# One of three tap additions of a depthwise convolution given to GpSimd, and two patch loads asked for earlier

## The chip, the core and the metric

The kernel runs on one core of a Trainium2 chip. Its engines work side by side and meet only through semaphores: TensorE (PE) multiplies, VectorE (DVE), ScalarE (ACT) and GpSimd (POOL) work element by element, SyncE (SP) issues most of the transfers. Each engine takes its own instructions strictly in the order in which they were written; one that waits holds up all behind it. The metric is the time of one execution on the device in microseconds (us), the median of the runs.

## What is computed

The reference is a two-layer transformer over 32 samples of 69 tokens (37 image tokens made from 36 patches and a class token, and 32 text tokens), 256 wide. Layer 0 has an attention with 16 heads and a mixture of eight experts; layer 1 has an attention and a feed-forward part of two quantized products with a depthwise convolution of three taps between them:

```python
h = bit_linear(x, w1)                                   # 256 -> 1024
h = depthwise_conv1d(h.transpose(0, 2, 1), conv_w, conv_b)   # 3 taps over the tokens
h = jax.nn.silu(h.transpose(0, 2, 1))
return bit_linear(h, w2)                                # 1024 -> 256
```

The part around the change is the convolution and the silu behind it: for each of 1024 channels `y[t] = w0 h[t-1] + w1 h[t] + w2 h[t+1] + b`, and then `silu(y)`.

## The kernel before

The samples go in 16 pairs. Each layer is a software pipeline written out by hand: `steps(engine, ...)` calls a body for each step s, and the body names, in the engine's own order, what it does in that step for pair s, pair s-1, and so on (`live(s, lag, PAIRS)` is true where pair s-lag exists). All dependences are semaphores counted per pair. The run falls into the load and start, layer 0 (some 17.5 us a step), the experts (from 330 to 430 us) and layer 1 (from 430 us to the end).

**The convolution in layer 1.** Its work for one pair lies on 128 partitions x (8 channel groups x 2 samples x 69 tokens). In step s and for pair p = s-5, VectorE scales the hidden rows out of PSUM (`scale_hidden`), multiplies them by the left and the right tap's weight into two tiles `taps[0]` and `taps[1]` (`left_tap` L1225, `right_tap` L1231; in the profile the tiles of this buffer all go by the name w), ScalarE makes the middle tap with the bias (`middle_tap`, L821) into `yc`, and VectorE adds the two side taps to `yc` in place: `add_left` (L1237) and `add_right` (L1243), 128x1088 each. Then ScalarE takes `tanh` (L850), VectorE makes `(tanh + 1) * yc` (`gate_hidden`, L1250), and later in the pipeline `hidden_max` (L1256), `scale_gated` (L1262), `round_up`, `round_down` (L827, L834) and the product `ffn_out` (L1817).

**VectorE's order** in a step of layer 1 ends as follows (lag behind the step in brackets): row maxima and shifted scores of the attention (2), `add_left` (5), `x_unscale` (4, L1338), `add_right` (5), `x_scale` (4, two instructions, L1326), `x_diagonal` (4, L1344), `x_round` (4, L1333), `z_unscale` (6, L1372), `add_projected` (3, L1271), `gate_hidden` (5), `stats2` (3, L961), `shift_scores` (2, L947), `row_sums` (2, L985), `variance2` (3), `norm_heads` (2, L1304), `add_ffn` (6, L1279). Of these, `add_right`, `x_diagonal` and `gate_hidden` read two tensors of SBUF; `x_unscale`, `x_scale`, `x_round` and `z_unscale` are TENSOR_SCALAR instructions with one tensor of SBUF; `add_projected`, `shift_scores`, `norm_heads` and `add_ffn` read PSUM and at most one tensor of SBUF.

**GpSimd's order** in a step of layer 1: `gather_results` (two indirect transfers, L579), `spread_query` 0 (lag 1, a 128x560 product into the tile qbd, L497; it waits for ScalarE's `move_q`), `mix` (L588; it waits for ScalarE's `scale_results`, L843), `deviation2` (L505 to L512), `add_bias` (L596), `spread_query` 1, `deviation1`, `spread_query` 2 and 3.

**ScalarE's order** around the change: `move_pt_g` 1, `tanh`, `exp_scores` 2, `move_q` (L684), `scale_results` (L843), `move_quantized`.

**TensorE** multiplies `ffn_out` of lag 6 behind `attend` 0 and 1; it needs the PSUM bank that `add_projected` reads out. Later in its step, the spread of a scale (`spread_scale1`, L1753) needs the bank that `norm_heads` 0 of the same step reads out.

**The start.** SP's queue asks for the token weights, the patches of pairs 0 and 1, constants, the text of pairs 0 and 1, then the weights of the first attention, and only then, for each further pair n, the patches and the text, each behind a wait:

```python
for n in range(2, PAIRS):
    sp.wait_ge(patches_in, 16 * n)
    sp.wait_ge(text_in, 16 * n)
    load_patches(n)
    load_text(n)
```

TensorE's `embed(i)` (L1564) needs both pairs of i // 2; `embed(2)`, the first that needs pairs 2 and 3, stands in its order ahead of `turn_x(0)` (L1470), the first step of layer 0's attention.

Of the kernel before, what the change touches and what calls it, by code (L numbers as in the profile page):

```python
# [22 lines left out]
ALU = mybir.AluOpType  # L23
# [3 lines left out]
B, T, D = 32, 69, 256  # L27
IMG = 37
PAIRS = B // 2
# [55 lines left out]
def live(s, lag, n):  # L85

    return not isinstance(s, int) or 0 <= s - lag < n
# [16 lines left out]
def read_after(order, bank, stage, p):  # L104

    lag = dict(order[bank])[stage]
    return reads(p + lag, order[bank], stage, done=True)
# [7 lines left out]
def wait(eng, sem, value):  # L115

    if not isinstance(value, int) or value > 0:
        eng.wait_ge(sem, value)


def steps(eng, n, lags, body):


    for s in range(n + lags):
        body(s)
# [23 lines left out]
def program(nc, a, out):  # L149
    ctx = ExitStack()  # L150
    with ctx:
# [120 lines left out]
        hs, yc, z = cut(0), cut(1), cut(2)  # L272
# [98 lines left out]
        def _(sp):  # L371
            def load_patches(n):
                sp.dma_start(patch_v[:, bass.ds(n, 1), :, :], a["patches"][:, bass.ds(n, 1), :, :]).then_inc(patches_in, 16)
# [17 lines left out]
                sp.dma_start(dst[:], a[name]).then_inc(attn0_w_in, 16)  # L391
            sp.dma_start(v_bias[:], a["bv0"].partition_broadcast(T)).then_inc(attn0_w_in, 16)
            sp.dma_start(v_bias1[:], a["bv1"]).then_inc(attn0_w_in, 16)
            sp.wait_ge(clears_done, 6)
            sp.dma_start(wo0[0:DH, :], a["wo0"]).then_inc(attn0_w_in, 16)
            sp.dma_start(wo0[DH:DH + 1, :], a["bo0"].unsqueeze(0)).then_inc(attn0_w_in, 16)
# [3 lines left out]
            sp.dma_start(rows[ROWS:ROWS + 1, :], a["zero_row"]).then_inc(zero_row_in, 16)  # L400
            for n in range(2, PAIRS):

                sp.wait_ge(patches_in, 16 * n)
                sp.wait_ge(text_in, 16 * n)
                load_patches(n)
                load_text(n)

            def store_tokens(p):
# [68 lines left out]
        def _(pool):  # L477
# [97 lines left out]
            def gather_results(p):  # L575

                wait(pool, h_mixed, p)
                for b in range(2):
                    pool.indirect_dma_start(yg[:, b, :], None, results, bass.IndirectOffsetOnAxis(yrow_i[:, 2 * p + b:2 * p + b + 1], 0)  # L579
                                            ).then_inc(y_gathered, 16)  # L580
# [9 lines left out]
            def add_bias(p):  # L590
# [4 lines left out]
                hp = h[:, 2 * p:2 * p + 2, :]  # L595
                pool.tensor_tensor(hp, hp, o_bias1[:].unsqueeze(1).broadcast_to([T, 2, D]), ALU.add).then_inc(bias_added, 1)  # L596

            def body1(s):
                if live(s, 0, PAIRS):
                    gather_results(s)  # L600
                if live(s, 1, PAIRS):
                    spread_query(s - 1, 0)
                if live(s, 0, PAIRS):
                    mix(s)
                if live(s, 3, PAIRS):
                    deviation2(s - 3)
                if live(s, 2, PAIRS):
                    add_bias(s - 2)
                if live(s, 1, PAIRS):
                    spread_query(s - 1, 1)  # L610
                if live(s, 0, PAIRS):
                    deviation1(s)
                if live(s, 1, PAIRS):
                    spread_query(s - 1, 2)
                    spread_query(s - 1, 3)

            steps(pool, PAIRS, 3, body1)
            pool.wait_ge(gathered[0], 16 * ((TILES + 1) // 2))


        @block.scalar
        def _(act):
# [55 lines left out]
            def move_q(S, BK, p, L):  # L678
                act.wait_ge(S["q_made"], p + 1)
                wait(act, S["qbd_made"], UNITS * p)  # L680
                if L == 0 and p == 0:
                    act.wait_ge(attn0_w_in, 16 * 8)
                for m in range(KC):
                    ins = act.activation(qt[:, m, :, :].rearrange("p b t -> p (b t)"),  # L684
                                         banks["c"][:, m * 2 * TP:(m + 1) * 2 * TP],
                                         ACT.Identity, bias=qk_bias[:, L, 0, m:m + 1])
                ins.then_inc(BK["c"], 1)
# [158 lines left out]
            def tanh(p):  # L846

                act.wait_ge(F["conv_added"], 2 * (p + 1))
                wait(act, F["z_int"], p)
                act.activation(z[:, :, :, 0:T], yc[:, :, :, 0:T], ACT.Tanh, scale=0.5).then_inc(F["tanh_made"], 1)  # L850
# [20 lines left out]
            def body1(s):  # L871
                if live(s, 2, PAIRS):
                    exp_scores(s - 2, 1)
                    move_pt_h(s - 2, 0)
                    move_pt_g(s - 2, 0)
                    move_v(S, BK, s - 2)
                if live(s, 6, PAIRS):
                    round_up(s - 6)
                if live(s, 3, PAIRS):
                    move_ot(S, BK, s - 3, 1)  # L880
                if live(s, 2, PAIRS):
                    move_pt_h(s - 2, 1)
                if live(s, 6, PAIRS):
                    round_down(s - 6)
                if live(s, 2, PAIRS):
                    move_pt_g(s - 2, 1)
                if live(s, 5, PAIRS):
                    tanh(s - 5)
                if live(s, 2, PAIRS):
                    exp_scores(s - 2, 2)  # L890
                if live(s, 1, PAIRS):
                    move_q(S, BK, s - 1, 1)
                if live(s, 0, PAIRS):
                    scale_results(s)
                if live(s, 4, PAIRS):
                    move_quantized(s - 4)
                if live(s, 2, PAIRS):
                    move_pt_g(s - 2, 2)
                    move_pt_h(s - 2, 2)
                if live(s, 4, PAIRS):  # L900
                    move_spread1(s - 4)
                if live(s, 2, PAIRS):
                    exp_scores(s - 2, 3)
                if live(s, 3, PAIRS):
                    norm2(s - 3)
                if live(s, 1, PAIRS):
                    move_k(S, BK, s - 1, 1)
                if live(s, 4, PAIRS):
                    middle_tap(s - 4, 0)
                    middle_tap(s - 4, 1)  # L910
                if live(s, 2, PAIRS):
                    move_pt_g(s - 2, 3)
                    move_pt_h(s - 2, 3)
                if live(s, 4, PAIRS):
                    middle_tap(s - 4, 2)
                if live(s, 0, PAIRS):
                    norm1(s)
                if live(s, 4, PAIRS):
                    middle_tap(s - 4, 3)
                if live(s, 1, PAIRS):  # L920
                    exp_scores(s - 1, 0)
                if live(s, 0, PAIRS):
                    move_xt(s)
# [4 lines left out]
        def _(dve):  # L928
# [53 lines left out]
            def row_sums(p, b):  # L982

                dve.wait_ge(S["attended"], UNITS * p + 2 * b + 2)
                dve.reciprocal(rden[:, b, :], heads[b][:, :, DH]).then_inc(S["rden_made"], 1)  # L985
# [241 lines left out]
            def right_tap(p):  # L1227

                for g, bank in enumerate(HIDDEN_BANKS):
                    dve.wait_ge(BK[bank], read_after(order, bank, f"hidden{g}", p))  # L1230
                dve.tensor_tensor(taps[1][:, :, :, 0:T - 1], hs[:, :, :, 1:T], tap_weight(2), ALU.mult).then_inc(F["right_made"], 1)  # L1231

            def add_left(p):
# [1 line left out]
                dve.wait_ge(F["left_made"], p + 1)  # L1235
                dve.wait_ge(F["conv_mid"], HFC * (p + 1))
                dve.tensor_tensor(yc[:, :, :, 1:T], yc[:, :, :, 1:T], taps[0][:, :, :, 1:T], ALU.add).then_inc(F["conv_added"], 1)  # L1237

            def add_right(p):

                dve.wait_ge(F["right_made"], p + 1)
                dve.wait_ge(F["conv_added"], 2 * p + 1)
                dve.tensor_tensor(yc[:, :, :, 0:T - 1], yc[:, :, :, 0:T - 1], taps[1][:, :, :, 0:T - 1],  # L1243
                                  ALU.add).then_inc(F["conv_added"], 1)

            def gate_hidden(p):

                dve.wait_ge(F["tanh_made"], p + 1)
                rows = lambda v: v[:, :, :, 0:T].rearrange("p j b t -> p (j b) t")
                dve.scalar_tensor_tensor(rows(z), rows(z), 1.0, rows(yc), ALU.add, ALU.mult).then_inc(F["z_made"], 1)  # L1250
# [123 lines left out]
            def body1(s):  # L1374
# [49 lines left out]
                    add_left(s - 5)  # L1424
                if live(s, 4, PAIRS):
                    x_unscale(s - 4)
                if live(s, 5, PAIRS):
                    add_right(s - 5)
                if live(s, 4, PAIRS):
                    x_scale(s - 4)  # L1430
                    x_diagonal(s - 4)
                    x_round(s - 4)
                if live(s, 6, PAIRS):
                    z_unscale(s - 6)
                if live(s, 3, PAIRS):
                    add_projected(s - 3)
                if live(s, 5, PAIRS):
                    gate_hidden(s - 5)
                if live(s, 3, PAIRS):
                    stats2(s - 3)  # L1440
                if live(s, 2, PAIRS):
                    shift_scores(s - 2, 3)
                    row_sums(s - 2, 0)
                if live(s, 3, PAIRS):
                    variance2(s - 3)
# [532 lines left out]
```

## Time and profile before

| | |
|---|---|
| median of 3 runs (lowest, highest) | 833.74 us (833.35 to 836.14) |
| the profiled execution's own time | 833.78 us |
| its span from first to last instruction | 832.0 us |
| busy in the span: PE, DVE, ACT, POOL | 92%, 72%, 55%, 46% |
| mean granted TensorE clock | 0.955 of 2.4 GHz |

The span is that of the instructions; the 1.8 us between it and the profiled execution's time lie around them. The profiled execution stands 0.04 us above the median. Busy time counts overlapping instructions once, and the shares are means over stages that differ: VectorE is 2 to 4 tenths busy among the experts and full in the middle of layer 1.

### The profile page before, as it was taken

Reading aid. Unit: us, or ns where it says so; the run is one execution under the profiler, and the core shown is the slowest. Engines: PE = TensorE matmul, PEld = TensorE weight load, DVE = VectorE, ACT = ScalarE, POOL = GpSimd, SP = SyncE. Lnnn points to the kernel's source line nnn. Section 1 sums busy time; section 2 is a strip of 40 time slices with the busy share of each in tenths; the row PEclk is TensorE's granted clock in tenths of the full one; section 3 lists DMA queues with packets and bytes.
Section 4 is the critical chain, followed back from the end, with each engine's and each line's share of the span. In section 5 each row is a group of like instructions: output and inputs, shape, how many; then the busy total and the mean of one; then the engine's idle time right before and its main releaser. Section 6 shows DMA issues by size and latency. Waiting matters only on the chain.

```text
span 832.0 us, 20790 instructions
## 1 busy us (share of the span) xinstructions
PE 761.6 (92%) x7213; PEld 700.7 (84%) x7213; DVE 595.5 (72%) x1446; ACT 458.2 (55%) x1047; POOL 384.7 (46%) x521
## 2 busy tenths in 40 slices
PE   4999999999999957999998998999999999999675
PEld 3999999999999946899997988888888888888574
DVE  1467777777778742344322468999999999999894
ACT  1455555555555440222213567788888888877452
POOL 1434545455555532222216577666666666643000
PEclk8999999999999968899998999999999999999579
DMA  5325322000000302677710000000000000000000
GB/s 177 99 66 208 61 62 26 13 8 9 9 16 9 98 15 71 195 223 205 219 46 13 13 9 8 16 15 15 14 16 14 15 14 16 15 9 8 10 13 14
DMA packets 27440, 43.27 MB, mean 52 GB/s; under 512 B 10549, under 2 KB 21722, under 8 KB 26826
## 3 DMA queue, kind: packets, MB, share of 16 engines
q1 hardware_dynamic: 17930, 33.03, 14.0%
q0 software_dynamic: 5808, 5.63, 3.1%
q10 hardware_dynamic: 3600, 3.28, 1.1%
q8 instruction: 60, 0.98, 0.6%
q14 instruction: 42, 0.34, 0.2%
HBM read 34.04 MB, written 7.88 MB: 50 GB/s over the span
## 4 chain that ended last, share of the span: by engine, by line
PE 55%; DVE 26%; issue 12%; DMA 4%; POOL 1%; ACT 1%; SPq 1%; DVEq 0%; ACTq 0%; POOLq 0%
PE bank_h L1553 5%; PE bank_d L1553 5%; PE bank_f L1529 4%; PE bank_e L1529 4%; PE bank_b L1516 4%; PE bank_e L1710 3%; PE bank_g L1538 3%; PE bank_c L1564 3%; PE bank_c L1722 3%; PE bank_f L1710 3%; PE bank_d L1722 3%; PE bank_c L1505 2%; PE bank_a L1505 2%; DVE diff L947 2%; DVE w L1262 2%
## 5 line engine op out<-in xcount | busy, mean ns | idle before, releaser
L497 POOL TENSOR_TENSOR qbd<-qt,consts_f 128x560 f32<-128x560 f32 x128 | 164.1, 1287 | 170.3 <-PE bank_e L1529 90.2
L644 ACT ACTIVATE prob<-diff 112x345 f32<-112x345 f32 x128 | 62.4, 488 | 34.6 <-DVE diff L947 34.5
L1553 PE MATMUL bank_h<-values,pt 69*69 69x68 f32 x1024 | 76.7, 230 | 2.0 <-ACT pt L661 1.7
L1553 PEld LDWEIGHTS bank_h<-values,pt 69*69 69x69 f32 x1024 | 72.1, 146 | 3.2 <-ACT pt L650 2.7
L1529 PEld LDWEIGHTS bank_e<-kt,qbd 128*112 128x112 f32 x640 | 72.2, 180 | 1.2
L1553 PEld LDWEIGHTS bank_d<-values,pt 69*69 69x69 f32 x1024 | 70.5, 143 | 2.2
L1529 PEld LDWEIGHTS bank_f<-kt,qbd 128*112 128x112 f32 x640 | 72.2, 180 | 0.0
L1529 PE MATMUL bank_e<-kt,qbd 128*112 128x69 f32 x640 | 71.9, 260 | 0.0
L1529 PE MATMUL bank_f<-kt,qbd 128*112 128x69 f32 x640 | 71.9, 260 | 0.0
L1553 PE MATMUL bank_d<-values,pt 69*69 69x68 f32 x1024 | 71.8, 226 | 0.0
L650 ACT ACTIVATE pt<-bank_g 69x336 f32<-69x336 f32 x128 | 57.4, 448 | 21.3 <-PE bank_g L1538 18.8
L505 POOL TENSOR_TENSOR veps<-mv,consts_f 69x2 f32<-69x2 f32 x64 | 12.4, 194 | 110.8 <-DVE mv L969 67.9
L1516 PE MATMUL bank_b<-wqkv,xt 128*69 128x256 f32 x256 | 60.8, 380 | 2.7 <-DVE am L1350 2.7
L821 ACT ACTIVATE w<-w,conv 128x138 f32<-128x138 f32 x128 | 54.6, 489 | 10.7 <-DVE w L1214 10.7
L1538 PE MATMUL bank_g<-consts_f,prob 112*128 112x112 f32 (+1 forms) x384 | 60.0, 265 | 0.3 <-issue 0.3
L561 POOL DMA_INDIRECT diff<-expert_rows,tile_tokens x25 | 23.9, 955 | 76.5 <-PE bank_a L1701 64.4
L661 ACT ACTIVATE pt<-bank_g 32x224 f32<-32x224 f32 x128 | 45.5, 356 | 22.6 <-PE bank_g L1538 18.8
L939 DVE TENSOR_REDUCE rowmax<-bank_e 112x5 f32<-112x345 f32 x64 | 32.7, 511 | 28.1 <-PE bank_e L1529 27.9
L1516 PEld LDWEIGHTS bank_b<-wqkv,xt 128*69 128x69 f32 x256 | 34.1, 141 | 19.0 <-issue 4.3
L710 ACT ACTIVATE xn<-h,shift,rstd 69x256 f32<-69x256 f32 x64 | 34.6, 589 | 23.2 <-POOL shift L512 23.2
L579 POOL DMA_INDIRECT base<-expert_results,yrow_i x32 | 40.7, 1273 | 9.8 <-issue 4.1
L509 POOL TENSOR_TENSOR rstd<-veps,consts_f 69x2 f32<-69x2 f32 x64 | 45.1, 704 | 0.0
(205 smaller groups left out, 1901.6 us busy)
## 6 DMA issues: line engine op xcount, KB each, us to landing
w<-in_w SPq DMA_DIRECT2D x25, 512.0 KB, 3.9
w<-in_w SPq DMA_DIRECT2D x1, 4096.0 KB, 14.1
patches<-in_patches SPq DMA_DIRECT2D x16, 222.0 KB, 2.6
expert_results<-prob ACTq DMA_DIRECT2D x25, 128.0 KB
expert_rows<-x SPq DMA_DIRECT2D x16, 138.0 KB
out<-h SPq DMA_DIRECT2D x16, 138.0 KB
f_raw<-in_f SPq DMA_DIRECT2D x2, 1024.0 KB, 7.9
wqkv<-in_wqkv SPq DMA_DIRECT2D x2, 768.0 KB
```

Source lines behind the costliest of these rows:

```text
L497: pool.tensor_tensor(qbd[u % 2][:], q.broadcast_to([128, NG, HPB, QG]), head_mask.unsqueeze(1).unsqueeze(3).broadcast_to([128, NG, HPB, QG ...
L509: pool.tensor_tensor(rstd[:, which, :], veps[:, which, :], cf[0:T, CF.at("minus_half")], ALU.pow).then_inc(S[done], 1)
L644: act.activation(prob[u % 2][:], diff[u % 2][:], ACT.Exp, scale=DH ** -0.5).then_inc(S["prob_made"], 1)
L650: act.activation(pt[u % 2][:, :, 2:NG, :].rearrange("t h g q -> t g h q"), banks["g"][0:T, 0:3 * SR].rearrange("t (g h q) -> t g h q", g=3 ...
L661: act.activation(pt[u % 2][0:32, :, 0:2, :].rearrange("t h g q -> t g h q"), banks["g"][GS:128, SR:3 * SR].rearrange("t (g h q) -> t g h q ...
L821: act.activation(yc[:, j, :, 0:T], hs[:, j, :, 0:T], ACT.Identity, bias=conv[:, j, 3:4], scale=conv[:, j, 1:2]).then_inc(F["conv_mid"], 1)
L1516: ins = mm(banks["b"][0:T, b * D:(b + 1) * D], xt[:, c, b, 0:T], wqkv[:, c, 2 * D:3 * D], start=c == 0, stop=c == KC - 1)
L1529: ins = mm(sc[:, at, :], qbd[u % 2][:, g, :, :].rearrange("p h q -> p (h q)"), kt[:, m, b, 0:T], start=False, stop=at == NG - 1)
L1538: ins = nc.tensor.transpose(banks["g"][0:n, at * SR:(at + 1) * SR], prob_t[u % 2][0:SR, first:first + n], ident[0:SR, 0:SR])
L1553: ins = mm(heads_out[b][:, hd * (DH + 1):(hd + 1 + AHEAD) * (DH + 1)], pt[u % 2][:, i, :, :].rearrange("k g q -> k (g q)")[:, 0:T], values ...
L1710: ins = mm(banks["ef"[k]][:, j * 128:(j + 1) * 128], w1[:, t % W1_SLOTS, c, j * 128:(j + 1) * 128], xgt[k][:, c * 128:(c + 1) * 128], star ...
L1722: ins = mm(banks["cd"[k]][:, 0:D], ht[k][:, c * 128:(c + 1) * 128], w2[:, bass.ds(e, 1), c, :].rearrange("p e n -> p (e n)"), start=c == 0 ...
```

## The change

GpSimd does `add_right` in place of VectorE, between its `gather_results` and its `spread_query` 0. For the tile's sake `right_tap` waits until the previous pair's additions are done. On ScalarE `tanh` moves behind `exp_scores` 2 and `move_q`. On VectorE `gate_hidden` moves behind `stats2` and `shift_scores` 3. GpSimd's loop in layer 1 runs two steps longer, to 21. On SP the patches of pairs 2 and 3 are asked for right behind the bias loads of the first attention, behind a wait for the patches of pairs 0 and 1 alone; further patches come two pairs at a time.

```diff
@@ block.sync
             sp.dma_start(v_bias1[:], a["bv1"]).then_inc(attn0_w_in, 16)
+            sp.wait_ge(patches_in, 32)
+            load_patches(2)
+            load_patches(3)
             sp.wait_ge(clears_done, 6)
...
             for n in range(2, PAIRS):
 
-                sp.wait_ge(patches_in, 16 * n)
+                if n % 2 == 0 and n > 2:
+                    sp.wait_ge(patches_in, 16 * n)
+                    load_patches(n)
+                    load_patches(n + 1)
                 sp.wait_ge(text_in, 16 * n)
-                load_patches(n)
                 load_text(n)
@@ block.gpsimd
+            def add_right(p):
+
+                pool.wait_ge(F["right_made"], p + 1)
+                pool.wait_ge(F["conv_added"], 2 * p + 1)
+                pool.tensor_tensor(yc[:, :, :, 0:T - 1], yc[:, :, :, 0:T - 1], taps[1][:, :, :, 0:T - 1],
+                                   ALU.add).then_inc(F["conv_added"], 1)
+
             def body1(s):
                 if live(s, 0, PAIRS):
                     gather_results(s)
+                if live(s, 5, PAIRS):
+                    add_right(s - 5)
                 if live(s, 1, PAIRS):
                     spread_query(s - 1, 0)
...
-            steps(pool, PAIRS, 3, body1)
+            steps(pool, PAIRS, 5, body1)
@@ block.scalar, body1
                     move_pt_g(s - 2, 1)
-                if live(s, 5, PAIRS):
-                    tanh(s - 5)
                 if live(s, 2, PAIRS):
                     exp_scores(s - 2, 2)
                 if live(s, 1, PAIRS):
                     move_q(S, BK, s - 1, 1)
+                if live(s, 5, PAIRS):
+                    tanh(s - 5)
                 if live(s, 0, PAIRS):
                     scale_results(s)
@@ block.vector
+                wait(dve, F["conv_added"], 2 * p)
                 dve.tensor_tensor(taps[1][:, :, :, 0:T - 1], hs[:, :, :, 1:T], tap_weight(2), ALU.mult).then_inc(F["right_made"], 1)
...
                 if live(s, 4, PAIRS):
                     x_unscale(s - 4)
-                if live(s, 5, PAIRS):
-                    add_right(s - 5)
-                if live(s, 4, PAIRS):
                     x_scale(s - 4)
...
                     add_projected(s - 3)
+                if live(s, 3, PAIRS):
+                    stats2(s - 3)
+                if live(s, 2, PAIRS):
+                    shift_scores(s - 2, 3)
                 if live(s, 5, PAIRS):
                     gate_hidden(s - 5)
-                if live(s, 3, PAIRS):
-                    stats2(s - 3)
-                if live(s, 2, PAIRS):
-                    shift_scores(s - 2, 3)
+                if live(s, 2, PAIRS):
                     row_sums(s - 2, 0)
```

## Rows read from the trace of the kernel before

**Rows 1.** Windows view, one step: length, busy PE, PEld, DVE, ACT, POOL, clock, DMA.

```profile
540.00:561.08 21.08, 19.89 (x205) 17.92 (x204) 21.04 (x48) 17.15 (x38) 13.34 (x17) 1.00 0.06 15
```

**Rows 2.** Chain that ended last, first and last `add_left` of 11 full steps.

```profile
529.12 1.20 DVE w L1237
...
740.07 1.20 DVE w L1237
```

**Rows 3.** Timeline of VectorE, one step: start us, us, instruction, shapes.

```profile
613.51 1.28 DVE L1237 TENSOR_TENSOR w<-w 128x1088 f32<-128x1088 f32 x1
...
614.90 1.29 DVE L1243 TENSOR_TENSOR w<-w 128x1088 f32<-128x1088 f32 x1
616.11 0.61 DVE L1326 TENSOR_SCALAR x<-x,qs 69x256 f32<-69x256 f32 x2
...
617.91 1.30 DVE L1250 SCALAR_TENSOR_TENSOR w<-w 128x1104 f32<-128x1104 f32 x1
619.12 0.74 DVE L961 BATCH_NORM_STATS2 stats<-h 69x6 f32<-69x256 f32 x2
...
620.20 0.24 DVE L985 RECIPROCAL rden<-bank_d 69x16 f32<-69x16 f32 x1
```

**Rows 4.** Timeline of ScalarE in the same step.

```profile
616.22 1.13 ACT L850 ACTIVATE w<-w 128x1104 f32<-128x1104 f32 x1
...
617.64 0.62 ACT L684 ACTIVATE qt<-bank_c,qk_bias 128x140 f32<-128x140 f32 x2
```

**Rows 5.** Source view, two GpSimd lines: ns shortest/median/longest, first and last start.

```profile
L588 POOL TENSOR_TENSOR h<-h,base x15: 1256/1262/1281, 448.2 to 725.5; 69x512 f32<-69x512 f32 x15
...
L505 POOL TENSOR_TENSOR veps<-mv,consts_f x64: 184/191/211, 15.1 to 786.5; 69x2 f32<-69x2 f32 x64
```

**Rows 6.** Source view of one VectorE line of layer 0.

```profile
L1046 DVE TENSOR_TENSOR lrel<-lg,lmax x16: 170/704/707, 56.2 to 311.2; 69x16 f32<-69x16 f32 x16
```

**Rows 7.** Timelines of GpSimd and VectorE, layer 0, 213 to 216 us.

```profile
213.54 2.23 POOL L497 TENSOR_TENSOR qbd<-qt,consts_f 128x560 f32<-128x560 f32 x2 [0.41 <-ACT qt L684]
...
214.00 0.71 DVE L1046 TENSOR_TENSOR lrel<-lg,lmax 69x16 f32<-69x16 f32 x1
214.74 1.06 DVE L1047 TENSOR_TENSOR cand<-lg,lmax 69x16 f32<-69x16 f32 x1
```

**Rows 8.** Timelines of GpSimd and VectorE, layer 1, 482 to 484 us.

```profile
482.19 1.15 POOL L497 TENSOR_TENSOR qbd<-qt,consts_f 128x560 f32<-128x560 f32 x1
...
482.88 0.48 DVE L1315 TENSOR_SCALAR am<-am 69x2 f32<-69x2 f32 x1
```

**Rows 9.** Timelines of GpSimd and VectorE, layer 1, 500 to 503 us.

```profile
500.24 1.27 POOL L512 TENSOR_TENSOR shift<-shift,rstd 69x2 f32<-69x2 f32 x1
...
500.17 1.29 DVE L1225 TENSOR_TENSOR w<-w,conv 128x1088 f32<-128x1088 f32 x1
501.38 1.28 DVE L1231 TENSOR_TENSOR w<-w,conv 128x1088 f32<-128x1088 f32 x1
```

**Rows 10.** TensorE's timeline, two places of layer 1, and a window behind the second.

```profile
514.51 0.63 PE L1753 MATMUL bank_d<-diag,consts_f 69*128 69x138 f32 x2 [2.27 <-DVE on L1304]
...
618.13 1.91 PE L1817 MATMUL bank_b<-f,w 128*69 128x256 bf16 x16
...
515.00:515.50 0.50, 0.50 (x4) 0.50 (x4) 0.50 (x1) 0.32 (x2) 0.50 (x2) 0.50 0.00 0
```

**Rows 11.** Timeline of the start, all engines, with idle time and its releaser.

```profile
15.34 0.35 SPq L373 DMA_DIRECT2D patches<-in_patches  x1
...
16.39 1.09 ACT L710 ACTIVATE xn<-h,shift,rstd 69x256 f32<-69x256 f32 x2 [4.07 <-POOL shift L512]
18.00 2.97 PEld L1564 LDWEIGHTS bank_c<-patches,w_tok 128*128 128x128 f32 x12 [5.25 <-DMA patches<-in_patches]
...
20.88 0.71 PEld L1470 LDWEIGHTS bank_a<-consts_f,xn 69*128 69x128 f32 x4
```

**Rows 12.** VectorE's timeline in the tail, with idle time and its releaser.

```profile
783.53 0.69 DVE L1271 TENSOR_TENSOR h<-bank_b,h 69x512 f32<-69x512 f32 x1 [1.58 <-PE bank_b L1766]
```

More of the change, by code:

```diff
@@ L1237, in add_left @@
                 dve.tensor_tensor(yc[:, :, :, 1:T], yc[:, :, :, 1:T], taps[0][:, :, :, 1:T], ALU.add).then_inc(F["conv_added"], 1)
[L1239 to L1244, printed above, removed]
             def gate_hidden(p):
@@ L1436, in body1 @@
                     add_projected(s - 3)
-                if live(s, 5, PAIRS):
-                    gate_hidden(s - 5)
                 if live(s, 3, PAIRS):
@@ L1442, in body1 @@
                     shift_scores(s - 2, 3)
+                if live(s, 5, PAIRS):
+                    gate_hidden(s - 5)
+                if live(s, 2, PAIRS):
                     row_sums(s - 2, 0)
```

## The prediction, made before the changed kernel was run

> **What bounds the kernel now.** I read the chain of waits first, then the windows, then the timelines of single engines. In the middle of layer 1 the chain lies on VectorE; from the first full `add_left` to the eleventh it repeats every (740.07 - 529.12) / 10 = 21.1 us [rows 2]. In a window of one such step VectorE is busy 21.04 of 21.08 us, TensorE 19.89, ScalarE 17.15 and GpSimd 13.34 [rows 1]: VectorE sets the step, TensorE stands 1.2 us behind it, and GpSimd seems to have 7.7 us free. At the start TensorE waits 5 us for the patches of pairs 2 and 3 [rows 11]. So both halves of the change aim at something that counts. What matters is what GpSimd's addition does to the VectorE instructions that run beside it.
>
> **The start.** SP asks for pair 3's patches only at 15.34; `embed(2)` starts on them at 18.00, and `turn_x(0)`, queued behind it, at 20.88, though its input was ready at 16.39 + 1.09 = 17.48 [rows 11]. Asked for in the seventh microsecond, 444 KB land well before 17.48: even behind all that is queued, and at the 2.66 us from 15.34 to 18.00 for each, they would be there by about 13 us (an estimate). Then `embed(2)` runs while the first rows are still being normalized, and `turn_x(0)` starts at 17.5: -3.4 us. Layer 0 behind it is a chain of steps that depend on each other alone, so the gain stays. Bounds: 0 (patches late by other transfers) and -4.5, if TensorE also keeps its full clock there. The later patches, two pairs at a time, run far ahead of their use: nothing.
>
> **What leaves VectorE.** `add_right` starts at 614.90 and the next instruction at 616.11 [rows 3]: -1.21 us in each of 16 steps. With nothing else the step would fall to some 19.9, TensorE's busy time [rows 1].
>
> **What GpSimd's addition takes.** It has no row. The nearest is `mix`, also an addition in place: 1.262 us for 512 elements a partition, and 0.191 for 2 elements [rows 5]. That is 2.1 ns an element above the shortest, so 1088 elements take 0.191 + 1086 x 0.0021 = 2.47 us. Bounds: 1.29 (no faster than VectorE's own [rows 3]) and 1.262 x 1088 / 512 = 2.68. I take 2.47, since the small row shows the fixed part.
>
> **The path through it without any disturbance.** `add_left` ends at 613.51 + 1.28 = 614.79. VectorE would come to the moved `gate_hidden` at 617.91 - 1.21 + 1.08 = 617.78, the 1.08 being `stats2` and `shift_scores` now ahead of it (619.12 to 620.20) [rows 3]. The input comes later: 614.79 + 2.47 + 1.13 for `tanh` [rows 4] and some 0.25 for three hand-overs is 618.64, and `row_sums` starts 1.21 later at 619.85 instead of 620.20: only -0.35 us a step. VectorE's saving goes mostly into waiting for a longer path.
>
> **What the two engines do to each other.** In layer 0 a VectorE instruction with two SBUF tensors of 16 elements, 0.170 us at best, has a median of 0.704 [rows 6]. The timelines say why: it starts at 214.00, while the first of two GpSimd products (213.54 on, 1.12 each) runs, and ends at 214.71, just after that product; the next one starts at 214.74 and ends at 215.80, just after the second [rows 7]. So VectorE stands still for a whole GpSimd instruction, and GpSimd's second got its turn between the two. A one-input TENSOR_SCALAR does the same: 0.48 us, from 482.88 to 483.36, ending with GpSimd's product (482.19 + 1.15 = 483.34) [rows 8]. The other way round, a tiny GpSimd product, 0.191 as a rule, takes 1.27 from 500.24, through all of `left_tap`, and ends at 501.51, just after `left_tap` and long before `right_tap` ends [rows 9]: whoever runs first is let finish, and the other comes next.
>
> The Trainium skill states this as a rule ("SBUF — State Buffer", section "Who interferes with whom"): GpSimd shares one pair of SBUF ports with VectorE, a VectorE instruction with two SBUF inputs or in a two-port mode contends for it, and the second to come is blocked for the whole of the first. The rows agree: 0.704 instead of 0.170. By the rows on two-input instructions alone the step would lose what rival 1 gives; by the rule, which counts TENSOR_SCALAR too, what the next paragraph gives.
>
> Now behind `add_left`. (a) The first `x_scale` is under way when GpSimd gets the semaphore; it ends at about 614.90 + 0.31 = 615.2 (half of the 0.61 of the pair [rows 3]). GpSimd's addition comes next, 615.2 to 617.67, and the second `x_scale`, due at 615.2, waits: +2.47. (b) `move_q` on ScalarE, which ended at 617.64 + 0.62 = 618.26 [rows 4], now stands ahead of `tanh` and ends 1.1 us sooner, at 617.1. So `spread_query` 0, next on GpSimd, is ready when the addition ends; it queues behind the one `x_scale` and goes ahead of `x_diagonal`, which has two SBUF inputs: +1.12 [rows 7]. Before, it started only at about 618.3 and itself gave way to `gate_hidden`. VectorE then reaches `gate_hidden` at 617.78 + 2.47 + 1.12 = 621.37, long after `tanh` (617.67 + 1.13 and hand-over, 618.9), and `row_sums` at 622.58 instead of 620.20: +2.38, rounded down for overlaps to +2.3 us a step. What waits behind VectorE: TensorE's `ffn_out`, which needs the bank that `add_projected` reads, moves from 618.13 [rows 10] by 2.4 us and leaves TensorE idle for about 2 us of the 2.4 by which the step grows.
>
> **The edits that cost nothing by themselves.** `right_tap`'s new wait is for the previous pair's addition, a step earlier. `stats2` and `shift_scores` ahead of `gate_hidden` only change places. `mix` needs `scale_results`, now behind `tanh`; GpSimd reaches it at about 619.9, before its old 620.2. If these covers went, each would cost the wait of its instruction, tenths of a microsecond.
>
> **The sum**, on the profiled execution's own 833.78 (its span and 1.8 us around it; the median of the runs is 0.04 lower). Eleven full steps [rows 2] at +2.3: +25.3. The first step with a convolution, not yet full: +1.0, for the longer path. The step after the eleven has no queries left to spread: 2.47 - 1.21 = +1.3. The next one hides it in VectorE's 1.58 us wait for the projection [rows 12]: 0. The last two pairs wait for the longer path, 2.47 - 1.21 and hand-overs: +1.5 and +1.4. The start: -3.4. Together +27.1: 861 us.
>
> **Rivals.**
> 1. *Only part of the blocking.* VectorE's short instructions get through before GpSimd's turn comes, or TENSOR_SCALAR is not held. Then the addition runs to 618.4, `gate_hidden` starts at 619.7 and the step loses 0.7 us. For it: only one row shows a held TENSOR_SCALAR [rows 8]. Against it: GpSimd's turn between two VectorE instructions [rows 9]. 11 x 0.7 + 5.2 - 3.4 = +9.5: 843 us; up to 850 if `mix` then also meets `gate_hidden`.
> 2. *No blocking to speak of* (the other sign): the longer path alone, -0.35 x 11, +5.2 in the first and the last steps, -3.4 at the start: -2.1, 831.7 us, and 830.6 if the start keeps its clock. It decides if a GpSimd addition of 2.47 us leaves `x_scale` and `x_diagonal` at 0.6 and 0.3 us. Against it: [rows 6 to 8]. It gains more if the addition is nearer to 1.3 than to 2.5: the step then falls to TensorE's 19.9, 11 x -1.2, and the time to about 820.
> 3. *TensorE's clock falls as well.* In the first convolution step TensorE idles 2.27 us, and the clock granted behind it is 0.50, the 1.2 GHz level [rows 10]. With 2 us of idleness in every step its part between `ffn_out` and the hidden products, slowed, would come up to 0.9 us late for VectorE: 11 x 0.9 on top, 871 us. Against it: the idleness is split in two, and VectorE has other work in that stretch.
> 4. *The patches don't land early*: +3.4 on any case, at most 864 with the forecast.
>
> **How the numbers follow.** Forecast 0.52, with the clock 0.10, partial blocking 0.20, none 0.14, slower by a little for other reasons 0.04. About 0.3%, 2.5 us, is what a measurement of this kernel can tell from no change, so faster means under 831.2: 0.08 of the 0.14, which has 830.6 and the fast addition in it. Same: the other 0.06, and 0.02 of the last case. Slower: 0.84. The range leaves out the case without blocking and a little at either end, 0.2 together: 839 (below rival 1's 843, for a longer hidden part) to 872 (the clock). The forecast's own range is 854 to 868: the addition's upper bound adds 0.2 us to each of 15 steps, +3, and [rows 7] leaves about 0.3 us a step in how the turns overlap.
>
> **What would show it.** In the profile after, one of the two `x_scale` instructions lasts near 2.5 us and `x_diagonal` near 1.2 in the full steps, GpSimd's addition stands at 2.5 to 2.9 with its wait; the step is 23.4 us long; TensorE has a 2 us wait before `ffn_out`, released by VectorE's `add_projected`; `turn_x(0)` starts near 17.5. Wrong would be: `x_scale` at its 0.3 and a VectorE wait ahead of `gate_hidden` on ScalarE's `tanh` (rivals 1 and 2), or TensorE windows with a clock under 1.00 in every step (rival 3). The forecast breaks if GpSimd's turn comes only when VectorE has nothing left to contend with.

## The result, and the profile after

| | before | after |
|---|---|---|
| median of 4 runs each (lowest, highest) | 833.55 us (831.99 to 836.14) | 869.08 us (867.88 to 870.49) |
| span of the profiled execution | 832.0 us | 867.5 us |
| mean granted TensorE clock | 0.955 | 0.935 |
| busy: PE, DVE, ACT, POOL | 92%, 72%, 55%, 46% | 90%, 72%, 53%, 48% |

The changed kernel is slower: 1.042 times the kernel before, 95% interval 1.039 to 1.044. The forecast was 861; the range, 839 to 872, holds the time, the likeliest case's own range, 854 to 868, misses it by 1 us, and the sum, made for the profiled execution, is 8.4 us short of that one's 869.33.

**The step.** The chain of waits again names VectorE's `add_left` once a step; start, length, engine and line, first and last of eleven:

```profile
530.65 1.20 DVE w L1252
...
769.45 1.20 DVE w L1252
```

The period is (769.45 - 530.65) / 10 = 23.88 us, where it was 21.1 [rows 2] and the forecast had 23.4. The windows view of one step (length, busy PE, PEld, DVE, ACT, POOL, clock, DMA), beside [rows 1]:

```profile
626.03:649.90 23.87, 21.59 (x205) 19.10 (x204) 23.16 (x48) 17.04 (x39) 15.32 (x18) 0.93 0.05 14
```

VectorE is busy 2.1 us longer though it has one large instruction less, and the clock is 0.93 instead of 1.00. VectorE's timeline in the next step shows where (compare [rows 3]):

```profile
649.90 1.28 DVE L1252 TENSOR_TENSOR w<-w 128x1088 f32<-128x1088 f32 x1
...
651.23 2.86 DVE L1334 TENSOR_SCALAR x<-x,qs 69x256 f32<-69x256 f32 x2
654.01 1.24 DVE L1352 TENSOR_TENSOR diag<-consts_f,qs 69x138 f32<-69x138 f32 x1
655.16 0.41 DVE L1341 TENSOR_SCALAR xq<-x 69x512 bf16<-69x512 f32 x1
655.63 0.68 DVE L1279 TENSOR_TENSOR h<-bank_b,h 69x512 f32<-69x512 f32 x1
...
657.43 1.29 DVE L1258 SCALAR_TENSOR_TENSOR w<-w 128x1104 f32<-128x1104 f32 x1
658.64 0.25 DVE L999 RECIPROCAL rden<-bank_d 69x16 f32<-69x16 f32 x1
...
660.06 0.87 DVE L1287 SCALAR_TENSOR_TENSOR h<-bank_b,qs,h 69x256 f32<-69x256 f32 x2 [0.65 <-PE bank_b L1823]
```

The two `x_scale` (L1334) take 2.86 us instead of 0.61, `x_diagonal` (L1352) 1.24 instead of 0.29. GpSimd, ScalarE and TensorE in the same stretch, each from its own timeline:

```profile
651.33 2.60 POOL L607 TENSOR_TENSOR w<-w 128x1088 f32<-128x1088 f32 x1 [1.09 <-DVE w L1252]
653.90 1.18 POOL L502 TENSOR_TENSOR qbd<-qt,consts_f 128x560 f32<-128x560 f32 x1
...
652.90 0.63 ACT L698 ACTIVATE qt<-bank_c,qk_bias 128x140 f32<-128x140 f32 x2
653.96 1.12 ACT L864 ACTIVATE w<-w 128x1104 f32<-128x1104 f32 x1 [0.44 <-POOL w L607]
...
656.45 3.57 PE L1823 MATMUL bank_b<-f,w 128*69 128x256 bf16 x16 [1.80 <-DVE h L1279]
```

GpSimd's addition (L607) ends at 653.93, and the second `x_scale` only then; `spread_query` 0 (L502) follows at once and ends at 655.08, and `x_diagonal` with it. `add_projected` (L1279) comes late, TensorE waits 1.80 us for it, and `ffn_out` (L1823) then takes 3.57 us instead of 1.91 [rows 10], at a granted clock of 0.50, the lower of its two levels; VectorE waits 0.65 us for that product before `add_ffn` (L1287).

**The start.** SP's request, TensorE's first product on the new patches, the first normalized rows and the first product of layer 0, beside [rows 11]:

```profile
7.06 0.91 SPq L373 DMA_DIRECT2D patches<-in_patches  x2
...
15.02 1.55 PEld L1570 LDWEIGHTS bank_c<-patches,w_tok 128*128 128x128 f32 x12 [1.67 <-DMA patches<-in_patches]
...
17.00 1.09 ACT L724 ACTIVATE xn<-h,shift,rstd 69x256 f32<-69x256 f32 x2 [4.08 <-POOL shift L517]
...
18.14 0.33 PEld L1476 LDWEIGHTS bank_a<-consts_f,xn 69*128 69x128 f32 x4 [1.57 <-ACT xn L724]
```

The patches land at 15.0, and `turn_x(0)` starts at 18.14 instead of 20.88; it waits for its rows now, which are normalized at 17.00 + 1.09 = 18.09, 0.61 later than before. By `embed(3)`, whose neighbours keep the full clock now (granted 1.00 from 18 to 21 us, 0.50 before), layer 0 is 3.63 us ahead (23.00 against 26.63), and its last value product still is (277.09 against 280.72).

### The profile page after: what moved, and what is told of

It reads as the page before. It is cut to its first block, busy times and chain, and to the rows that moved or that the text cites. A ratio compares the mean times of both kernels' runs of the same rounds, so it can differ in the third digit from the quotient of the medians.

```text
span 867.5 us, 20776 instructions
## 1 busy us (share of the span) xinstructions
PE 780.3 (90%) x7213; PEld 713.2 (82%) x7213; DVE 623.6 (72%) x1430; ACT 456.8 (53%) x1047; POOL 417.5 (48%) x537
## 4 chain that ended last, share of the span: by engine, by line
PE 58%; DVE 25%; issue 9%; DMA 3%; POOL 2%; ACT 1%; DVEq 0%; SPq 0%; ACTq 0%; POOLq 0%
PE bank_b L1823 5%; PE bank_h L1559 5%; PE bank_d L1559 4%; PE bank_f L1535 4%; PE bank_e L1535 4%; DVE x L1334 4%; PE bank_b L1522 4%; PE bank_g L1544 3%; PE bank_c L1570 3%; PE bank_e L1716 3%; PE bank_c L1728 3%; PE bank_f L1716 2%; PE bank_a L1511 2%; PE bank_d L1728 2%; PE bank_c L1511 2%
## 5 line engine op out<-in xcount | busy, mean ns | idle before, releaser
L502 POOL TENSOR_TENSOR qbd<-qt,consts_f 128x560 f32<-128x560 f32 x128 | 156.2, 1226 | 117.5 <-PE bank_e L1535 92.4
L1823 PE MATMUL bank_b<-f,w 128*69 128x256 bf16 x256 | 49.3, 374 | 24.0 <-DVE h L1279 21.7
L607 POOL TENSOR_TENSOR w<-w 128x1088 f32<-128x1088 f32 x16 | 41.5, 2591 | 49.8 <-DVE w L1252 49.8
L1823 PEld LDWEIGHTS bank_b<-f,w 128*69 128x69 bf16 x256 | 38.8, 158 | 31.7 <-issue 23.8
```

The source lines that it names most:

```text
L502: pool.tensor_tensor(qbd[u % 2][:], q.broadcast_to([128, NG, HPB, QG]), head_mask.unsqueeze(1).unsqueeze(3).broadcast_to([128, NG, HPB, QG ...
L1823: ins = mm(banks["b"][0:T, b * D:(b + 1) * D], zb[:, j, b, 0:T], f2[:, j, :], start=j == 0, stop=j == HFC - 1)
```

## Experiments

Ten kernels ran, one of them twice, in three groups; ratios are to the kernel before on the same chip. "Step" is the distance of two `add_left` in the middle of layer 1, 21.09 us before and 23.88 after.

| kernel | ratio (95% interval) | step, us |
|---|---|---|
| the changed kernel | 1.0418 (1.0391 to 1.0444) | 23.88 |
| `e_busy`: TensorE kept busy ahead of `ffn_out` | 1.0314 (1.0280 to 1.0349) | 23.16 |
| `e_tanh_first`: `tanh` back in its old place | 1.0243 (1.0205 to 1.0281) | 22.56 |
| `e_orders`: moved orders, addition on VectorE | 1.0142 (1.0118 to 1.0166) | 22.27 |
| `e_ends`: pairs 0 and 12 to 15 on VectorE | 1.0374 (1.0343 to 1.0406) | 23.86 |
| `e_ahead`: held instructions ahead of `add_left` | 1.0153 (1.0119 to 1.0186) | 22.14 |
| `e_earlier`: and `add_left` earlier | 0.9868 (0.9838 to 0.9898) | 20.30 |
| `e_earlier_again` | 0.9890 (0.9871 to 0.9909) | 20.31 |
| `e_earlier_ends`: and the ends on VectorE | 0.9896 (0.9871 to 0.9920) | 20.30 |
| `e_earlier_dve`: that order, addition on VectorE | 1.0016 (0.9998 to 1.0034) | 21.27 |
| `e_earlier_late`: that order, patches as before | 0.9928 (0.9910 to 0.9947) | 20.30 |
| `e_patches`: before, with the early patches | 0.9977 (0.9958 to 0.9996) | 21.09 |

**The clock.** What does `ffn_out` at the lower level cost? The edit fills TensorE's wait (its other part, which lets `idle_products` write to another bank, is left out here):

```diff
 def ffn_out(p):
     if p >= PAIRS - 3:
         idle_products(11)
+    else:
+        idle_products(7, banks["a"][:, 0:128])
     pe.wait_ge(F["z_int"], p + 1)
```

> The changed kernel with seven idle products of 128x128 on TensorE ahead of ffn_out in the full steps, in its wait of 1.80 us. Theory: the clock falls because TensorE idles there; ffn_out goes from 3.57 back to about 1.9 us, VectorE's wait of 0.65 us for it ends, the step falls from 23.9 to 23.2 us and the time to about 861. Rival: the slow product is hidden anyway, or VectorE's wait only moves to the next product; then 867 to 870.

TensorE's timeline (its first row holds the seven products, each counted as two) and the windows view of a step:

```profile
654.09 1.78 PE L1469 MATMUL bank_a<-consts_f 128*128 128x128 f32 x14
656.06 1.91 PE L1825 MATMUL bank_b<-f,w 128*69 128x256 bf16 x16 [0.20 <-DVE h L1279]
...
649.50:672.66 23.16, 21.64 (x219) 19.50 (x218) 23.09 (x47) 17.01 (x39) 15.31 (x18) 1.00 0.05 13
```

The wait shrinks to 0.20, `ffn_out` takes 1.91, the clock stays at 1.00 and the step loses 0.72 us. The `x_scale` pair still takes 2.86 and `x_diagonal` 1.23. So 0.72 of the 2.79 us by which the step grew are TensorE's clock.

**The second turn of GpSimd.** `tanh` goes back ahead of `exp_scores` 2 and `move_q`:

```diff
+                if live(s, 5, PAIRS):
+                    tanh(s - 5)
                 if live(s, 2, PAIRS):
                     exp_scores(s - 2, 2)
                 if live(s, 1, PAIRS):
                     move_q(S, BK, s - 1, 1)
-                if live(s, 5, PAIRS):
-                    tanh(s - 5)
```

> The changed kernel with tanh back ahead of exp_scores 2 and move_q on ScalarE, so that spread_query 0 is not ready when GpSimd's addition ends. Theory: the 1.23 us of x_diagonal are spread_query 0 going ahead of it; it falls to 0.29, spread_query meets gate_hidden instead for up to 0.5 us, and the step loses 0.5 to 0.9 us: 859 to 863. Rival: x_diagonal waits for something else and the time stays near 869, or gate_hidden loses all that x_diagonal gains.

From the timelines of VectorE, GpSimd and TensorE:

```profile
646.36 2.86 DVE L1334 TENSOR_SCALAR x<-x,qs 69x256 f32<-69x256 f32 x2
649.14 0.29 DVE L1352 TENSOR_TENSOR diag<-consts_f,qs 69x138 f32<-69x138 f32 x1
...
651.21 2.70 POOL L502 TENSOR_TENSOR qbd<-qt,consts_f 128x560 f32<-128x560 f32 x1 [2.15 <-ACT qt L698]
...
650.64 1.91 PE L1823 MATMUL bank_b<-f,w 128*69 128x256 bf16 x16 [0.94 <-DVE h L1279]
```

`x_diagonal` is free again, `spread_query` 0 comes later and itself gives way to `gate_hidden` (2.70 us). The step loses 1.32 us, more than expected, since TensorE's wait falls from 1.80 to 0.94 us as well and the clock stays up: two terms went with one edit. With the clock at the 0.72 us of `e_busy`, 0.60 would be left for the turn.

**The moved orders alone**, with `add_right` back on VectorE behind `x_unscale`, everything else as in the changed kernel:

> The changed kernel with the right tap's addition back on VectorE, behind x_unscale as before; the patches and the moved orders of tanh, gate_hidden, stats2 and shift_scores stay. Theory: the moved orders cost nothing, the whole loss is GpSimd's addition: step 21.1 us, time as with the patches alone, 0.3 per cent under the kernel before at most. Rival: tanh behind move_q holds gate_hidden up, 0.3 to 1 us a step, and the time is 836 to 845.

The theory fell, and the rival named the wrong wait: the step is 22.27 us, 1.18 over the kernel before. From the timelines of GpSimd and VectorE:

```profile
621.03 1.14 POOL L502 TENSOR_TENSOR qbd<-qt,consts_f 128x560 f32<-128x560 f32 x1 [3.36 <-ACT qt L689]
...
620.99 1.20 DVE L1378 TENSOR_SCALAR qs<-am,f_mean 69x2 f32<-69x2 f32 x1
```

With `move_q` ahead of `tanh`, `spread_query` 0 starts among VectorE's SBUF instructions and now goes ahead of `z_unscale`: 69x2 elements take 1.20 us instead of 0.22, ending at 622.19 with GpSimd's product (622.17). That is 0.98 of the 1.18; the other 0.2 comes between `add_projected` and `row_sums`, where VectorE's own moved order lies, which no run tried alone. So the moved order on ScalarE costs about 1 us a step whoever does the addition (in the changed kernel `x_diagonal` loses 0.95), and the addition with `tanh` in its old place, VectorE's moved order included, 22.56 - 21.09 = 1.47.

**The ends.** GpSimd keeps the addition of pairs 1 to 11 only:

> The changed kernel with the right tap's addition of pair 0 and of pairs 12 to 15 back on VectorE; GpSimd keeps pairs 1 to 11. Theory: the first convolution step cost 3.5 us instead of the forecast 1.0, because x_scale waits for an indirect transfer's issue and the addition and a product behind it on GpSimd, and the last four pairs 3.1 together; taken back, the time falls by 5.5 to 6.6 us, to about 863, and the full steps stay at 23.9. Rival: these steps wait for something else than GpSimd's addition; then the time stays within 2 us of 869.

Half of it held. From pair 12's `add_left` to the end of the span it takes 71.6 us instead of 74.6 (before: 71.5): the 3 us of the last four pairs come back. The first convolution step does not: 26.05 us from its `add_left` to the next, 25.47 in the changed kernel, 22.00 before. The two `x_scale` are no longer held there (0.60), but TensorE idles 3.17 us before `spread_scale1`, as in the changed kernel, and its granted clock stays at 0.50 until about 524 us; in `e_orders`, behind the same 3.17 us, it is back by 517. From `add_left` to `spread_scale1` the step takes 8.61 us instead of 10.53 (7.47 before), so the time lost to blocking does come back; from there to the next `add_left` it takes 17.44 instead of 14.94 (14.53 before). What that step loses here lies in this stretch, at the lower level; why it lasts longer in one kernel than in another is open.

**VectorE's order.** If only instructions with two SBUF inputs and TENSOR_SCALAR are held, the others can stand beside the addition (the edit is shortened, several calls to a line):

```diff
+                x_unscale, x_scale, x_diagonal, x_round (s - 4); z_unscale(s - 6)
                 add_left(s - 5)
-                x_unscale, x_scale, x_diagonal, x_round (s - 4); z_unscale(s - 6)
                 add_projected, stats2 (s - 3); shift_scores(s - 2, 3)
-                gate_hidden(s - 5)
                 row_sums(s - 2, 0); variance2(s - 3); norm_heads(s - 2, 0); add_ffn(s - 6)
+                gate_hidden(s - 5)
```

> The changed kernel with VectorE's order rewritten around GpSimd's addition: the instructions that work from SBUF to SBUF (x_unscale, x_scale, x_diagonal, x_round, z_unscale) go ahead of add_left, gate_hidden behind add_ffn; behind add_left stand add_projected, stats2, shift_scores, row_sums, variance2, norm_heads and add_ffn. Theory: GpSimd's addition holds only instructions with two SBUF inputs and TENSOR_SCALAR, so nothing is held; the step falls to VectorE's 19.8 us and a wait of about 0.8 for tanh, 20.6, and the time to 826 to 830. Rival: any VectorE instruction that reads SBUF is held (stats2 then takes 2.5 us more): step 23, time 857 to 865.

GpSimd's addition and VectorE's instructions beside and behind it, from their timelines:

```profile
621.14 2.52 POOL L607 TENSOR_TENSOR w<-w 128x1088 f32<-128x1088 f32 x1 [2.51 <-DVE w L1252]
...
621.09 0.69 DVE L1279 TENSOR_TENSOR h<-bank_b,h 69x512 f32<-69x512 f32 x1
621.81 0.75 DVE L975 BATCH_NORM_STATS2 stats<-h 69x6 f32<-69x256 f32 x2
622.48 0.50 DVE L961 TENSOR_TENSOR diff<-bank_f,rowmax 112x345 f32<-112x345 f32 x1
...
624.84 0.87 DVE L1287 SCALAR_TENSOR_TENSOR h<-bank_b,qs,h 69x256 f32<-69x256 f32 x2 [0.62 <-PE bank_b L1823]
```

The mechanism held: three instructions run inside the addition at their old durations, so reading SBUF as such is not what stalls. This is what the Trainium skill ("SBUF — State Buffer", section "Who interferes with whom") says of a VectorE instruction with one SBUF input outside the two-port modes, and these rows agree (0.75 us for the two `stats2` instructions here, and 0.75 for two of the same shape at 13.92 in the kernel before, where GpSimd is idle). The number missed, 22.14 instead of 20.6: VectorE now waits for `ffn_out` (0.62 us here, up to 1.0 in other steps), with `gate_hidden` queued behind, and a TENSOR_SCALAR further on, `z_step` (L1363, 69x2), is held beside a GpSimd product, 0.87 us in the median instead of 0.14.

So `add_left` and the five instructions move further ahead, in front of `row_max` 2, `shift_scores` 2 and `row_max` 3, which read PSUM, and `gate_hidden` in front of `norm_heads` 0 (shortened again):

```diff
                 scale_gated(s - 6)
+                x_inverse, x_unscale, x_scale, x_diagonal, x_round (s - 4); z_unscale(s - 6)
+                add_left(s - 5)
                 row_max(s - 2, 2)
-                x_inverse(s - 4)
                 shift_scores(s - 2, 2); row_max(s - 2, 3)
                 ...
                 row_sums(s - 2, 0); variance2(s - 3)
+                gate_hidden(s - 5)
                 norm_heads(s - 2, 0); add_ffn(s - 6)
```

> The changed kernel with VectorE's order as in the run that puts the instructions from SBUF to SBUF ahead of add_left, and add_left with them ahead of row_max 2, shift_scores 2 and row_max 3; gate_hidden stands ahead of norm_heads 0 and add_ffn. Theory: in the run before VectorE waited 1.1 us a step for ffn_out and attend, with gate_hidden queued behind; with the addition 1.5 us earlier and gate_hidden ahead of these waits the step falls from 22.1 to 20.5 to 21.1 us, and the time to 831 to 840. Rival: the delayed scores make ScalarE and TensorE late, and the step stays at 22 or more.

It beats both kernels: 0.987 and, repeated, 0.989 of the kernel before, 824 us; step and time are below what was expected. The windows view of a step, and all `x_scale` of the kernel from the source view (ns shortest, median, longest):

```profile
608.27:628.57 20.30, 19.84 (x204) 17.95 (x204) 19.94 (x47) 17.14 (x39) 15.50 (x18) 1.00 0.06 17
...
L1334 DVE TENSOR_SCALAR x<-x,qs x32: 339/345/387, 485.7 to 784.8; 69x256 f32<-69x256 f32 x32
```

In the changed kernel the same row reads

```profile
L1334 DVE TENSOR_SCALAR x<-x,qs x32: 341/346/4537, 487.7 to 830.5; 69x256 f32<-69x256 f32 x32
```

Now none of them is held (`z_unscale` still takes 0.56 us instead of 0.22), VectorE has 19.94 us of work, TensorE 19.84, and the chain of waits runs along TensorE. With the ends on VectorE too nothing more is gained:

> The same order, with the right tap's addition of pair 0 and of pairs 12 to 15 on VectorE. Theory: the ends no longer lose the 5 to 6 us that the longer path costs there, so with a step of 20.5 to 21.1 us the time is 823 to 833, under the kernel before. Rival: the step is no shorter than the 21.1 us of the kernel before, and nothing is left but the patches' gain or less.

The step is 20.30, but the ratio 0.9896 lies with the other two; from pair 12's `add_left` to the end it takes 73.4 us instead of 73.8. The theory on the ends fails in this order.

**Which part gives the gain?** One thing taken out at a time:

> The order that gave 20.3 us a step once more, beside the two kernels that each take one thing out of it: 0.985 to 0.989 of the kernel before.

> The same order of VectorE, ScalarE and SP, with the right tap's addition on VectorE, behind add_left. Theory: the gain of 0.8 us a step comes from the 1.2 us that leave VectorE, which now has nothing held beside the addition; with the addition back on it VectorE is the bound again, the step 21.1 to 21.5 us and the time 830 to 837. Rival: the order of the instructions alone gives the gain (fewer waits for spread_query 0), the step stays under 20.6 us and the time under 826.

> The same kernel with SP's patch requests as in the kernel before. Theory: the early requests are worth 1.9 us, as the run with them alone measured, up to 3.6, as layer 0 shows; the time is 0.2 to 0.4 per cent above that of the same order with the early requests. Rival: nothing of it reaches the end, and the two are equal within 0.1 per cent.

With the addition back on VectorE the ratio is 1.0016, and the windows view shows VectorE full again:

```profile
611.31:632.58 21.27, 20.02 (x204) 17.93 (x204) 21.03 (x48) 17.13 (x39) 13.30 (x17) 1.00 0.06 15
```

The order alone gives nothing (with the early patches and no new order the ratio is 0.9977, not higher); the gain is the 1.1 us (21.03 - 19.94) that leave VectorE. Late patches cost 828.37 - 824.73 = 3.6 us. The patches alone, on the kernel before:

> The kernel before with SP's patch requests alone moved. Theory: the 3.6 us by which layer 0 runs earlier in the changed kernel come from here and last to the end of layer 0, where up to 1.2 us are lost because TensorE's clock falls in another place; 830 to 832 us against 833.5. Rival: layer 1 waits for something that starts no earlier, and the time stays at 833.5.

This measured 0.9977, 1.9 us, with a span of 828.6 instead of 832.0. The two answers, 1.9 and 3.6 us, have wide intervals (0.3 to 3.5 us for the first); a gain reaches the end in both.

## Why the prediction was nearly right, and what was mis-sized

The places are distances of `add_left` in the two traces:

| stretch | forecast | measured |
|---|---|---|
| start to the first `add_left` | -3.4 | 505.10 - 507.04 = -1.9 |
| first convolution step | +1.0 | 25.47 - 22.00 = +3.5 |
| eleven full steps | +25.3 | 262.29 - 231.44 = +30.9 |
| the step after | +1.3 | 18.53 - 17.60 = +0.9 |
| the next | 0 | 17.55 - 19.21 = -1.7 |
| last two pairs | +1.5 and +1.4 | +1.3 and +2.5 |
| sum | +27.1 | +35.5 |

**The blocking was right.** GpSimd's addition takes 2.59 us in the mean (2.47 forecast, 2.50 where VectorE does nothing beside it, at 845.39 in the tail). The second `x_scale` is blocked for all of it, and `spread_query` 0 goes ahead of `x_diagonal`. So the engines do not meet only through semaphores: these instructions wait for each other with none between them. `row_sums` starts 658.64 - 649.90 = 8.74 us after `add_left` instead of 6.69 [rows 3]: +2.05, where the working had +2.38, rounded to +2.3. The hold at `x_diagonal` belongs to `move_q` ahead of `tanh`, as the step had it; `e_orders` adds that it would cost about as much without the addition, by way of `z_unscale`. No blocking (rival 2) and partial blocking (rival 1) did not happen; a VectorE order in which almost nothing is blocked did bring the step near the TensorE bound that rival 2 had.

**The clock term was mis-sized.** The sum took TensorE's 2 us of idleness as free, and set the clock aside as rival 3, at 0.10 and up to 0.9 us a step. It came true beside the blocking: 0.72 us a step by `e_busy`, about 8 us over eleven steps. The argument against it, that the idleness is split in two, failed: 1.80 us of it stand in one piece, ahead of `ffn_out`, and VectorE's other work does not cover the slow product, as its 0.65 us of waiting show. Blocking and clock together give 2.05 + 0.72 = 2.77 of the 2.80 a step. So what came is rival 3 and not the forecast: its 871 is nearer to the 869 measured, and the sign named for it, a clock under 1.00 in every full step, is there (0.93). That the sum is not further off is luck: the blocking was over-sized by 0.25 us a step, 2.8 us in eleven, and hides a third of the missing clock term.

**The other misses.** The first convolution step was given 1.0 for the longer path and nothing for blocking. From the timelines of VectorE and TensorE:

```profile
506.43 4.80 DVE L1334 TENSOR_SCALAR x<-x,qs 69x256 f32<-69x256 f32 x2
...
515.63 0.80 PE L1759 MATMUL bank_d<-diag,consts_f 69*128 69x138 f32 x2 [3.17 <-DVE on L1312]
```

GpSimd held the two `x_scale` there for 4.80 us, and TensorE's wait grew from 2.27 [rows 10] to 3.17. `spread_scale1`, behind that wait, starts 10.53 us after `add_left` instead of 514.51 - 507.04 = 7.47: 3.06 of the 3.47 us are lost before it, and only 0.4 behind it, at the lower level of the clock. So this miss is blocking in the main. In the step that was to be 0, `ffn_out` takes 1.91 us instead of 3.56, so the clock gives 1.7 back; the waits ahead of it (2.10 and 0.87 us) are the same in both traces, and why the level differs is open. At the end the 22 products that stand ahead of the last `ffn_out` take 4.90 us instead of 4.04, and it takes 2.46 instead of 2.07: the clock again.

**The start.** It is 3.6 us to the end of layer 0, within 0.2 of the forecast, but by two misses that cancel: `turn_x(0)` starts 2.7 us earlier and not 3.4, as its rows are late, and the full clock, which the working had only as a bound, gives 0.9. (The patches landed at 15.0 and not at 13, which cost nothing.) "The gain stays" did not hold in this pair of traces. At the end of layer 0 TensorE's clock falls earlier than before in the last `attend`; its first row after and before:

```profile
290.88 1.80 PE L1559 MATMUL bank_h<-values,pt 69*69 69x68 f32 x16 [0.30 <-issue]
```

```profile
294.50 1.19 PE L1553 MATMUL bank_h<-values,pt 69*69 69x68 f32 x16 [0.30 <-issue]
```

That product and the two behind it take back 1.2 us, and 0.5 more go between there and the first `add_left`. One pair of traces does not settle it: `e_patches`, with the same start, keeps the higher level at that product (290.33, 1.19 us). TensorE's first product of layer 1 starts between 439.81 and 445.09 us in the eleven traces with early patches, 442.6 in the mean, and at 444.00 and 446.90 in the two with late ones: 2.9 us apart in the mean.

## What to carry to other kernels

Before work is moved from VectorE to GpSimd, list what VectorE will run beside it: here TENSOR_SCALAR and two-input SBUF instructions stood still for a whole GpSimd instruction, PSUM readers and batch-norm statistics did not, and putting the second kind there turned a 4% loss into a 1% gain. An edit that only makes an instruction ready earlier is not free either: it can take a turn that another needed. Where a stall leaves TensorE idle, price the products behind it at both clock levels.

## What the runs showed of the hardware that was not expected

An indirect transfer's issue on GpSimd can be part of the same contention. In the first convolution step, from GpSimd's timeline of the changed kernel:

```profile
503.37 1.29 POOL L584 DMA_INDIRECT base<-expert_results,yrow_i  x1 [0.20 <-issue]
504.97 2.47 POOL L584 DMA_INDIRECT base<-expert_results,yrow_i  x1 [0.30 <-issue]
507.47 2.52 POOL L607 TENSOR_TENSOR w<-w 128x1088 f32<-128x1088 f32 x1
509.92 1.15 POOL L502 TENSOR_TENSOR qbd<-qt,consts_f 128x560 f32<-128x560 f32 x1
```

The second issue, beside `add_left` (505.10 to 506.38), takes 2.47 us instead of the 1.18 or 1.19 of the other steps, longer by `add_left`'s length. The kernel before has it too (506.91, 2.47). It is the place that does it: in `e_ahead`, where the same issue (506.34) is over before `add_left` starts (507.68), it takes 1.19. And where `add_left` starts 0.84 us into an issue, neither is longer (612.67, 1.19 us in the kernel before; `add_left` at 613.51 [rows 3]).

The second `x_scale`, due beside that issue, was let through only at about 511, after the addition and the product too: three GpSimd instructions in a row went ahead of it. So the other engine does not always come next, as the working had it from [rows 9]. And TensorE's clock fell behind a wait of 1.80 us in every full step and stayed up behind one of 0.94 in the same place of `e_tanh_first`.
